# First attention layer: side work of a tile moved to earlier blocks, and three side banks given out anew

## The chip, the cores and the metric

The kernel runs on one NeuronCore of a Trainium2 chip. The metric is device time in microseconds (us) of one launch, as a median over runs; the kernel before takes 2586.37 us (three runs, 2585.43 to 2586.95). One further execution was recorded by the hardware profiler, and all durations below are from that one.

Five engines run side by side, each through its own list of instructions in order, and they wait for each other on semaphores: TensorE (PE; its weight loads are listed as PEld), VectorE (DVE), ScalarE (ACT), GpSimd (POOL) and SyncE (SP, which here only issues DMAs). TensorE writes to PSUM only, which has eight banks.

## The reference, cut to what matters

```python
x = X_embed                                   # (8, 512, 256) = 4096 rows of 256
x = x + attn_a(layernorm(x), ...)             # the layer that the change touches
x = x + ffn(layernorm(x), ...)
x = x + attn_b(layernorm(x), ...)
x = x + ffn(layernorm(x), ...)

def attn_a(X, ...):                           # 16 heads of 16
    Q, K, V = (X @ W + b  for each of q, k, v), reshaped to (N, 16, 512, 16)
    scores = (Q / 16) @ (K / 16).T
    A = softmax(scores, axis=2)               # over the axis of the queries
    Out = einsum('neab,neax->neax', A, V)     # V times the row sums of A
    return Out.reshape(N, L, 256) @ Wo + bo
```

The reshape takes 32 rows of the input as one head, so one tile of 128 input rows holds four complete heads of 512 by 512 scores, and the tiles don't depend on each other.

## The kernel before, in words

`build_attention_a` walks over 32 tiles of 128 rows. A tile is worked through in 16 blocks, s = 0 to 15. One block is one score matmul 128x512 on PE (`scores`, L574) into one of four PSUM banks `S`, one maximum on DVE over it (`maximum`, L471) and one exponential on ACT (`exp`, L399), which also gives the row's denominator. The score matmul of block n waits for the exponential of block n-4, since it needs that bank again. Every fourth block closes a group: DVE inverts the four denominators (`invert`, L476) and PE forms the weighted sums of the group (`row_sums`, L583, eight passes).

Beside these blocks each tile carries "side work" for its neighbours, and tables of numbers say behind which block each engine does it. While the blocks belong to tile i:

- SP loads the rows of tile i+3. DVE takes their mean and variance (`statistics`, L445 and L448, table entry `DVE_STATS`). POOL normalises them (`normalise`, L304, L307, L312).
- PE transposes the normalised rows of tile i+2 (`transpose_x`, L529, `PE_XT`), ACT copies the result to SBUF (`copy_xn_T`, L382, `ACT_XT`), PE projects it to q and k in two halves (`project_qk`, L538, `PE_QK`) and to v (`project_v`, L548, `PE_V`). DVE adds the biases (`add_qk`, L453, `DVE_QK`; `add_v`, L458, `DVE_V`).
- POOL splits q and k of tile i+2 into a high and a low part (`split`, two instructions L322 and two L329, output `parts`).
- PE transposes the parts of tile i+1, which POOL split one tile earlier, in four pieces (`transpose_parts`, L566, `PE_T`; called T0 to T3 below). ACT copies T0 and T2 (`copy_t`, L390, `ACT_T`), DVE copies T1 and T3 (`copy_t`, L465, `DVE_T`). When all four copies are there, SP moves the lower half to `k_T` by DMA (`move_k`); block 0 of the next tile waits for that DMA.
- Of older tiles: ACT copies the row sums of tile i-1 out (`copy_rs`, L406), they go through DRAM, POOL weighs v with them (`weigh`, L336 and L338); PE transposes the product of tile i-2 (`transpose_o`, L594), ACT copies it (`copy_o_T`, L412), PE multiplies by Wo (`output`, L600), DVE adds the residual (`add_residual`, L482).
- POOL also splits the expert weights that a later stage uses (`split_weights`, L347 and L349).

POOL's order within a tile is fixed by the code: `weigh`, `normalise(i+3)`, `split(i+2)`, `split_weights`. So `split(i+2)` can't begin before `normalise(i+3)` is done, and that waits for `statistics(i+3)` of DVE.

The side work shares three PSUM banks, `M[0]` to `M[2]`. Which user has which bank is set by `T_BANK`, `XT_BANK`, `QK_BANK`, `V_BANK`, `OT_BANK` and `WO_BANK`; a user waits until the bank's last user has been copied out, and these waits stand at the head of each PE function.

Of the kernel before, what the change touches and what calls it, by code (L numbers as in the profile page):

```python
# [16 lines left out]
TILES = T // P  # L17
# [16 lines left out]
def build_attention_a(nc, x_in, Wq, bq, Wk, bk, Wv, bv, Wo, bo, x_out, v_d, rs_d, slot_rows, ext_sb, ext_d,  # L34
# [15 lines left out]
    with ExitStack() as ctx:  # L50
# [77 lines left out]
        t_by_act = sem("t_by_act")  # L128
        t_by_dve = sem("t_by_dve")
# [15 lines left out]
        y_ready = sem("y_ready")  # L145
# [14 lines left out]
        def has(i, back):  # L160

            return not isinstance(i, int) or i >= back
# [3 lines left out]


        PE_R = {1: -2, 5: -1, 9: 0, 13: 1}
        PE_OT, PE_WO, PE_XT, PE_QK, PE_V = 0, 3, 5, (11, 13), 14
        PE_T = {6: 0, 7: 1, 9: 2, 10: 3}  # L170
        ACT_OT, ACT_RS, ACT_XT = 0, 3, 4
        ACT_T = {5: 0, 8: 2}
        DVE_INV = {3: -1, 7: 0, 11: 1, 15: 2}
        DVE_Y, DVE_STATS, DVE_QK, DVE_V = 4, 9, 13, 15
        DVE_T = {8: 1, 11: 3}

        @block.sync
        def _(sp):
# [192 lines left out]
            return qk_T[:, p, :, 4 * n:4 * n + 4, :].rearrange("p e c r -> p c e r")  # L371


        T_BANK = [0, 2, 0, 1]
        XT_BANK, QK_BANK, V_BANK, OT_BANK, WO_BANK = 1, 2, 0, 1, 1

        @block.scalar
        def _(act):
# [44 lines left out]
            def step(i, p, h):  # L423
                for s in range(16):
# [97 lines left out]
        def _(pe):  # L522
            def transpose_x(j, p):
                wait(pe, xn_ready, j + 1)

                wait(pe, y_ready, j - 3)
                wait(pe, xn_T_ready, j)
                for k in range(KD):
                    last = nc.tensor.transpose(M[XT_BANK][:, k * P:(k + 1) * P], xn[:, p, k * P:(k + 1) * P], ident[:])  # L529
                last.then_inc(xt_ps, 1)  # L530

            def project_qk(j, p, k):
                if k == 0:
                    wait(pe, xn_T_ready, j + 1)

                    wait(pe, t_by_dve, 2 * (j - 1) + 1 if not isinstance(j, int) or j >= 2 else 0)
                    wait(pe, qk_ready, j)
                product = nc.tensor.matmul(M[QK_BANK][:], xn_T[:, p, k, :], w_qkv[:, k, 0:2 * D],  # L538
                                           start=k == 0, stop=k == KD - 1)
                if k == KD - 1:  # L540
                    product.then_inc(qk_ps, 1)

            def project_v(j, p):

                wait(pe, t_by_act, 2 * j if not isinstance(j, int) or j >= 2 else 0)
                wait(pe, v_ready, j)
                for k in range(KD):
                    last = nc.tensor.matmul(M[V_BANK][:, 0:D], xn_T[:, p, k, :], w_qkv[:, k, 2 * D:3 * D],  # L548
                                            start=k == 0, stop=k == KD - 1)
                last.then_inc(v_ps, 1)  # L550

            def transpose_parts(j, p, n):
                wait(pe, parts_ready, 2 * (j + 1))
                start = isinstance(j, int) and j == 0

                if n == 0:
                    wait(pe, v_ready, j + 1 + start)
                elif n == 1:
                    wait(pe, qk_ready, j + 1 + start)
                elif n == 2:  # L560
                    wait(pe, t_by_act, 2 * j + 1)
                else:
                    wait(pe, xn_T_ready, j + 2)
                for c in range(4):

                    last = nc.tensor.transpose(M[T_BANK[n]][:, c * P:(c + 1) * P].bitcast(F32R),  # L566
                                               parts[:, p, 4 * n + c, :, :].rearrange("p a x -> p (a x)")
                                               .bitcast(F32R), ident_r[:])
                last.then_inc(t_ps, 1)
# [7 lines left out]
            def row_sums(i, group, g):  # L577

                wait(pe, inv_done, group + 1)
                if g == 0:  # L580
                    wait(pe, rs_copied, i)
                for e in range(4):
                    last = nc.tensor.matmul(RS[e * R:(e + 1) * R, :], inv[:, g, e:e + 1].broadcast_to([P, R]),  # L583
                                            e_t[:, g, e, :], start=g == 0, stop=g == 3)
                last.then_inc(rs_done, 1)

            def transpose_o(j, p):
                wait(pe, out_ready, j + 1)

                if isinstance(j, int) and j >= TILES - 2:  # L590
                    wait(pe, t_by_dve, 2 * (TILES + 1))
                    wait(pe, y_ready, j)
                for k in range(KD):
                    last = nc.tensor.transpose(M[OT_BANK][:, k * P:(k + 1) * P], o_t[:, p, k * P:(k + 1) * P], ident[:])  # L594
                last.then_inc(ot_ps, 1)
# [20 lines left out]
            def step(i, p, h):  # L616
                for s in range(16):
                    if s == 0:
                        wait(pe, k_T_moved[p], 8 * (i - p) + 16)
                    scores(i, p, s // 4, s % 4)  # L620
                    if s in PE_R and has(4 * i, -PE_R[s]):
                        g = PE_R[s] % 4
                        row_sums(i, 4 * i + PE_R[s], g)
                    if s == PE_OT and has(i, 2):
                        transpose_o(i - 2, p)
                    if s == PE_WO and has(i, 2):
                        output(i - 2, p)
                    if s == PE_XT:
                        transpose_x(i + 2, p)
                    if s in PE_T:  # L630
                        transpose_parts(i + 1, 1 - p, PE_T[s])
                    if s in PE_QK:
                        project_qk(i + 2, p, PE_QK.index(s))
                    if s == PE_V:
                        project_v(i + 2, p)
# [84 lines left out]
def build_attention_b(nc, x_in, W_qkv, b_qkv_d, W_out, b_out, x_out, ext_d):  # L720

    N = TILES
    with ExitStack() as ctx:
# [112 lines left out]
        PE_QK, PE_OUT, PE_XT, PE_WO, PE_OT, PE_V = 1, 3, 5, 6, 8, 10  # L836
        PE_T = {10: 0, 12: 1, 13: 2, 15: 3}
        PE_PV, ACT_O = 11, 12
        ACT_OUT, ACT_XT = 2, 3
        ACT_T = {9: 0, 12: 2, 14: 3}  # L840
        DVE_STATS, DVE_QK, DVE_Y, DVE_O, DVE_V, DVE_T1 = 1, 3, 7, 8, 10, 13
# [182 lines left out]
        def _(act):  # L1024
# [47 lines left out]
            def step(i, k):  # L1072
                for s in range(16):
# [8 lines left out]
                    if s == ACT_XT:  # L1082
                        copy_xn_T(i + AHEAD + 1, k + AHEAD + 1)
                    if s in ACT_T:
                        copy_t(i + AHEAD, k + AHEAD, ACT_T[s])

# [125 lines left out]
        def _(pe):  # L1212
# [130 lines left out]
            def step(i, k):  # L1343
                m = i + AHEAD
                for s in range(16):
# [11 lines left out]
                    if s == PE_V:  # L1357
                        project_v(m, k + AHEAD)
                    if s in PE_T:
                        transpose_parts(m, PE_T[s])  # L1360
                    if s == PE_XT:
# [834 lines left out]
```

## Time and profile before

| | |
|---|---|
| median of three runs | 2586.37 us |
| the profiled execution's own time | 2583.56 us |
| its span from the first to the last instruction | 2581.8 us |
| first attention layer, first to last score matmul | 39.1 to 558.5 us |
| one steady tile | 16.12 us |
| in that tile busy: PE, DVE, ACT, POOL | 14.46, 13.42, 13.20, 11.34 us |
| DMA queues in that tile | 0.73 busy, 199 GB/s |

The change touches the first attention layer alone, which is a fifth of the span; the rest belongs to the two feed-forward stages and the second attention layer. Where the page gives a busy share over the whole span (PE 89%, DVE 62%, ACT 52%, POOL 44%) it averages over all of these, so the tile is read by itself. The timeline merges neighbouring instructions of one group: its second column is their busy time and "x2" their number; "[1.27 <-DMA ...]" is idle time ahead of them and what ended it. PE's records overlap, since matmuls are pipelined; how long PE is held is read from one start to the next.

### The profile page before, as it was taken

Reading aid. Unit: us, or ns where it says so; the run is one execution under the profiler, and the core shown is the slowest. Engines: PE = TensorE matmul, PEld = TensorE weight load, DVE = VectorE, ACT = ScalarE, POOL = GpSimd, SP = SyncE. Lnnn points to the kernel's source line nnn. Section 1 sums busy time; section 2 is a strip of 40 time slices with the busy share of each in tenths; the row PEclk is TensorE's granted clock in tenths of the full one; section 3 lists DMA queues with packets and bytes.
Section 4 is the critical chain, followed back from the end, with each engine's and each line's share of the span. In section 5 each row is a group of like instructions: output and inputs, shape, how many; then the busy total and the mean of one; then the engine's idle time right before and its main releaser. Section 6 shows DMA issues by size and latency. Waiting matters only on the chain. (4 is left out here: it accounts for less than half of the span.)

```text
span 2581.8 us, 61321 instructions
## 1 busy us (share of the span) xinstructions
PE 2299.9 (89%) x17024; PEld 1740.0 (67%) x17025; DVE 1601.3 (62%) x3615; ACT 1348.6 (52%) x2961; POOL 1133.4 (44%) x1335
## 2 busy tenths in 40 slices
PE   5888888865999999995899999999996799999998
PEld 3444444432888888884677777777774588888886
DVE  4788888857444444444688887887886544444443
ACT  3788888854222222221678777777774322222222
POOL 4676766752661333335333333333332373333333
PEclk8999999987999999998899999999998899999999
DMA  4777777767332454334311111111114432444432
GB/s 119 189 196 196 196 196 195 195 172 289 116 115 58 109 135 100 51 53 119 90 40 45 45 45 37 44 45 42 45 45 174 181 120 92 95 100 96 99 50 44
DMA packets 225540, 282.20 MB, mean 109 GB/s; under 512 B 25250, under 2 KB 188834, under 8 KB 219170
## 3 DMA queue, kind: packets, MB, share of 16 engines
q1 hardware_dynamic: 178914, 226.35, 29.5%
q0 software_dynamic: 26880, 35.80, 8.3%
q10 hardware_dynamic: 19584, 17.97, 2.6%
q8 instruction: 91, 1.49, 0.3%
q14 instruction: 71, 0.58, 0.1%
HBM read 135.33 MB, written 110.11 MB: 95 GB/s over the span
## 5 line engine op out<-in xcount | busy, mean ns | idle before, releaser
L1130 DVE CUSTOM_DVE_ANT_0 ab_e_t<-ab_s,ab_toep 128x512 f32<-128x512 f32 x512 | 347.1, 689 | 129.8 <-PE ab_s L1284 127.7
L2024 DVE TENSOR_TENSOR f_hid_T_low<-f_h,f_hid_T_high 128x512 fp32r<-128x512 f32 x208 | 143.9, 692 | 450.3 <-ACT f_hid_T_high L1871 450.3
L1866 ACT ACTIVATE f_gate<-f_a 128x512 f32<-128x512 f32 x208 | 124.2, 597 | 550.5 <-PE f_a L2077 550.5
L399 ACT ACTIVATE aa_e_t<-aa_s,aa_neg_max 128x512 f32<-128x512 f32 x512 | 350.6, 704 | 85.4 <-DVE aa_neg_max L471 82.4
L1040 ACT ACTIVATE ab_e_t<-ab_e_t,ab_neg_max 128x512 f32<-128x512 f32 x512 | 363.5, 721 | 23.6 <-DVE ab_neg_max L1130 23.4
L471 DVE TENSOR_REDUCE aa_neg_max<-aa_s 128x1 f32<-128x512 f32 x512 | 335.2, 684 | 63.2 <-PE aa_s L574 59.7
L1292 PE MATMUL ab_et<-ab_ident_r,ab_e_t 128*128 128x128 f32 x2048 | 319.0, 279 | 21.5 <-DVE ab_e_T L1140 19.1
L574 PE MATMUL aa_s<-aa_qk_T,aa_k_T 128*128 128x512 f32 x512 | 251.0, 523 | 59.2 <-DMA aa_k_T<-aa_qk_T 45.0
L966 POOL TENSOR_SCALAR ab_parts<-ab_qk 128x512 fp32r<-128x512 f32 x68 | 100.6, 1496 | 445.8 <-DVE ab_qk L1108 445.7
L1292 PEld LDWEIGHTS ab_et<-ab_ident_r,ab_e_t 128*128 128x128 f32 x2048 | 231.1, 141 | 90.9 <-ACT ab_e_t L1040 41.7
L1284 PE MATMUL ab_s<-ab_k_T,ab_q_apart 128*128 128x512 f32 x512 | 247.2, 484 | 17.3 <-DMA ab_q_apart<-ab_q_T 8.6
L1049 ACT ACTIVATE ab_e_T<-ab_et 128x512 f32<-128x512 f32 x256 | 153.1, 598 | 137.3 <-PE ab_et L1292 137.3
L1839 POOL DMA_INDIRECT out_x<-f_y_t,f_idx_add x72 | 112.4, 1561 | 251.1 <-DVE f_y_t L2011 189.2
L1839 POOL DMA_INDIRECT after_f<-f_y_t,f_idx_add x72 | 112.4, 1561 | 246.6 <-DVE f_y_t L2011 164.7
L1860 ACT ACTIVATE f_x_T_high<-f_x 128x256 fp32r<-128x256 f32 x208 | 80.2, 386 | 219.7 <-PE f_x L2064 219.7
L574 PEld LDWEIGHTS aa_s<-aa_qk_T,aa_k_T 128*128 128x128 f32 x512 | 95.0, 191 | 139.1 <-ACT aa_e_t L399 88.5
L2077 PE MATMUL f_a<-f_w_up,f_x_T_high 128*128 x576 | 163.4, 405 | 22.4 <-issue 22.4
L1140 DVE COPY ab_e_T<-ab_et 128x512 f32<-128x512 f32 x256 | 175.5, 686 | 2.5 <-PE ab_et L1292 2.5
L2097 PE MATMUL f_y<-f_w_down,f_hid_T_high 128*128 x1152 | 173.0, 292 | 1.5 <-ACT f_hid_T_high L1871 1.5
L2077 PE MATMUL f_b<-f_w_up,f_x_T_high 128*128 x576 | 168.7, 414 | 0.0
L1816 POOL DMA_INDIRECT slot_rows<-f_x_t,f_idx x128 | 124.6, 973 | 75.1 <-POOL f_idx L1811 55.6
L2006 DVE TENSOR_TENSOR f_hid<-f_gate,f_b 128x512 f32<-128x512 f32 x208 | 143.1, 688 | 14.1 <-PE f_b L2077 2.6
(234 smaller groups left out, 5109.2 us busy)
## 6 DMA issues: line engine op xcount, KB each, us to landing
f_w_up<-experts_up SPq DMA_DIRECT2D x16, 2048.0 KB, 8.5
f_x_t<-slot_rows ACTq DMA_DIRECT2D x136, 129.0 KB, 2.2
aa_k_T<-aa_qk_T SPq DMA_DIRECT2D x33, 512.0 KB, 4.3
ab_q_apart<-ab_q_T SPq DMA_DIRECT2D x66, 256.0 KB, 3.8
slot_rows<-aa_blank SPq DMA_DIRECT2D x64, 258.0 KB, 3.6
experts_up<-aa_w_split SPq DMA_DIRECT2D x32, 512.0 KB, 3.7
f_w_down<-experts_down SPq DMA_DIRECT2D x16, 1024.0 KB, 11.5
aa_w_raw<-in_L_ffn_We SPq DMA_DIRECT2D x33, 256.0 KB, 4.3
```

Of the source, the lines that this page charges most:

```text
L399: nc.scalar.activation(e_t[:, g, e, :], S[e][:], ACT.Exp, bias=shift, scale=-1.0, accum_out=den[:, g, e:e + 1]).then_inc(exp_done, 1)
L471: nc.vector.tensor_reduce(neg_max[:, 4 * (g % 2) + e:4 * (g % 2) + e + 1], S[e][:], AX.X, ALU.min)\
L574: nc.tensor.matmul(S[e][:], k_T[:, p, e, g * P:(g + 1) * P], qk_T[:, p, e, :, :].rearrange("p c r -> p (c r)"), start=True, stop=True).the ...
L1040: nc.scalar.activation(e_t[:, q, :], e_t[:, q, :], ACT.Exp, bias=neg_max[:, q:q + 1], scale=-1.0)\
L1049: nc.scalar.activation(e_T[:, g % 2, s % 4, :, :], psum_heads(ET[0][:]), ACT.Copy).then_inc(et_by_act, 1)
L1130: nc.vector.tensor_tensor_reduce(out=e_t[:, s % 8, :], in0=S[(k * 16 + s) % 3][:], in1=toep[:, s, at:at + SEQ], scale=1.0, scalar=3.0e38, ...
L1140: nc.vector.tensor_copy(e_T[:, g % 2, s % 4, :, :], psum_heads(ET[1][:])).then_inc(et_by_dve, 1)
L1284: nc.tensor.matmul(S[(k * 16 + s) % 3][:], q_apart[:, k % 2, s, :], k_T[:, k // IB % 2, s // 2, :], start=True, stop=True).then_inc(s_done, 1)
L1292: last = nc.tensor.transpose(ET[s % 2][:, c * P:(c + 1) * P], e_t[:, s % 8, c * P:(c + 1) * P], ident[:])
L1839: pool.indirect_dma_start(out=x_out[:, :], in_=y_t[:, r % 2, :], in_offset=None, compute_op=ALU.add, out_offset=bass.IndirectOffsetOnAxis( ...
L2077: last = nc.tensor.matmul(out[p][:], x_T_parts[values_part][:, p, k, :], w, start=values_part + w_part + k == 0, stop=values_part == 1 and ...
L2097: last = nc.tensor.matmul(Y[p][:, 0:D], hid_T_parts[values_part][:, p, k, :], w, start=values_part + w_part + k == 0, stop=values_part == ...
```

## The change

The tables of block numbers and banks get new values, the transposes of x go ahead of those of o within a block, and the waits at the heads of the PE functions are those of the new users of each bank. No instruction on data is added or removed.

```diff
-        PE_OT, PE_WO, PE_XT, PE_QK, PE_V = 0, 3, 5, (11, 13), 14
-        PE_T = {6: 0, 7: 1, 9: 2, 10: 3}
-        ACT_OT, ACT_RS, ACT_XT = 0, 3, 4
-        ACT_T = {5: 0, 8: 2}
+        PE_XT, PE_OT, PE_WO, PE_QK, PE_V = 0, 1, 4, (8, 10), 11
+        PE_T = {2: 0, 3: 1, 6: 2, 7: 3}
+        ACT_XT, ACT_OT, ACT_RS = 0, 1, 4
+        ACT_T = {2: 0, 6: 2}
         DVE_INV = {3: -1, 7: 0, 11: 1, 15: 2}
-        DVE_Y, DVE_STATS, DVE_QK, DVE_V = 4, 9, 13, 15
-        DVE_T = {8: 1, 11: 3}
+        DVE_Y, DVE_STATS, DVE_QK, DVE_V = 5, 13, 10, 11
+        DVE_T = {3: 1, 7: 3}
...
-        T_BANK = [0, 2, 0, 1]
-        XT_BANK, QK_BANK, V_BANK, OT_BANK, WO_BANK = 1, 2, 0, 1, 1
+        T_BANK = [2, 1, 2, 1]
+        XT_BANK, QK_BANK, V_BANK, OT_BANK, WO_BANK = 1, 2, 0, 0, 0
...
             def project_qk(j, p, k):
                 if k == 0:
                     wait(pe, xn_T_ready, j + 1)
-                    wait(pe, t_by_dve, 2 * (j - 1) + 1 if not isinstance(j, int) or j >= 2 else 0)
+                    wait(pe, t_by_act, 2 * j if not isinstance(j, int) or j >= 2 else 0)
                     wait(pe, qk_ready, j)
...
```

The entry `DVE_STATS` goes the other way, from block 9 to block 13. The other waits change as follows: `transpose_x` waits for the DVE copies of the last tile instead of `y_ready`, `project_v` for `y_ready` instead of the ACT copies, `transpose_o` for `v_ready` and `y_ready`, and T0, T1 and T3 for the last user of their new bank. The instructions of POOL and SP and their order are the same in both kernels.

In the loop, PE's list between the second score block's side work and T0/T1 reads as follows before (s0 to s3 are the score banks, m0 to m2 the side banks; L529 is the transpose of x, L566 that of the parts, L594 that of o, L583 the row sums; ISA and REGISTER_ALU rows carry waits or loop registers).

```order
L24 REGISTER_ALU [waits aa_y_ready,aa_xn_ready]
L529 MATMUL aa_m1<-aa_ident,aa_xn 128x128 [waits aa_xn_T_ready]
L529 MATMUL aa_m1<-aa_ident,aa_xn 128x128
L24 REGISTER_ALU
L574 MATMUL aa_s2<-aa_qk_T,aa_k_T 128x512 [waits aa_exp_done]
L24 REGISTER_ALU
L566 MATMUL aa_m0<-aa_ident_r,aa_parts 128x128 [waits aa_v_ready,aa_parts_ready]
L566 MATMUL aa_m0<-aa_ident_r,aa_parts 128x128 x3
L24 REGISTER_ALU
L574 MATMUL aa_s3<-aa_qk_T,aa_k_T 128x512 [waits aa_exp_done]
L566 MATMUL aa_m2<-aa_ident_r,aa_parts 128x128 [waits aa_qk_ready,aa_parts_ready]
```

That is block 6 of the tile (the second use of bank s2). After the change T0 stands at block 2 (the line numbers of the PE functions are one higher there).

```order
L24 REGISTER_ALU [waits aa_v_ready,aa_out_ready]
L594 MATMUL aa_m0<-aa_ident,aa_o_t 128x128 [waits aa_y_ready]
L594 MATMUL aa_m0<-aa_ident,aa_o_t 128x128
L24 REGISTER_ALU
L575 MATMUL aa_s2<-aa_qk_T,aa_k_T 128x512 [waits aa_exp_done]
L24 REGISTER_ALU
L567 MATMUL aa_m2<-aa_ident_r,aa_parts 128x128 [waits aa_qk_ready,aa_parts_ready]
L567 MATMUL aa_m2<-aa_ident_r,aa_parts 128x128 x3
L575 MATMUL aa_s3<-aa_qk_T,aa_k_T 128x512 [waits aa_exp_done]
L567 MATMUL aa_m1<-aa_ident_r,aa_parts 128x128 [waits aa_xn_T_ready,aa_parts_ready]
```

T0's wait for `parts_ready` moved four blocks ahead, and so did T1's; the score matmuls of blocks 3 and on now stand behind it.

On DVE, the statistics stood before at block 9, four blocks ahead of `add_qk` (L453, not in this piece).

```order
L465 CAST aa_qk_T<-aa_m2 128x4x4x32 [waits aa_k_T_moved1]
L24 REGISTER_ALU
L471 TENSOR_REDUCE aa_neg_max<-aa_s1 128x1 [waits aa_s_done]
L24 ISA
L24 REGISTER_ALU [waits aa_x_loaded1]
L445 BN_STATS aa_stats<-aa_x_t 128x6 [waits aa_mv_done]
L24 REGISTER_ALU
L448 BN_AGGR aa_mean_var<-aa_stats 128x2 [waits aa_stats_done,aa_xn_ready]
```

After the change they stand at block 13, three blocks behind `add_qk` (L453 at block 10).

```order
L476 RECIPROCAL aa_inv<-aa_den 128x4 [waits aa_exp_done]
L24 ISA [waits aa_v_ps]
L458 TENSOR_TENSOR aa_v_t<-aa_m0,aa_b_qkv 128x256 [waits aa_v_stored0]
L24 REGISTER_ALU
L471 TENSOR_REDUCE aa_neg_max<-aa_s0 128x1 [waits aa_s_done]
L24 REGISTER_ALU
L471 TENSOR_REDUCE aa_neg_max<-aa_s1 128x1 [waits aa_s_done]
L24 REGISTER_ALU
L445 BN_STATS aa_stats<-aa_x_t 128x6 [waits aa_mv_done,aa_x_loaded1]
L24 REGISTER_ALU
L448 BN_AGGR aa_mean_var<-aa_stats 128x2 [waits aa_stats_done,aa_xn_ready]
```

So the order of the two producers that POOL waits for is turned round: the statistics came first, now `add_qk` does.

The first half of the q and k projection on PE stands after the change at block 8 and waits for the ACT copies of T0 and T2.

```order
L575 MATMUL aa_s0<-aa_qk_T,aa_k_T 128x512 [waits aa_exp_done]
L539 MATMUL aa_m2<-aa_w_qkv,aa_xn_T 128x512 [waits aa_qk_ready,aa_t_by_act,aa_xn_T_ready]
L24 REGISTER_ALU
L575 MATMUL aa_s1<-aa_qk_T,aa_k_T 128x512 [waits aa_exp_done]
L24 REGISTER_ALU
L584 MATMUL aa_rs<-aa_e_t,aa_inv 32x512 [waits aa_rs_copied,aa_inv_done]
L584 MATMUL aa_rs<-aa_e_t,aa_inv 32x512 x3
```

Before, it stood at block 11 and waited in that place for DVE's copy of T1.

```order
L574 MATMUL aa_s3<-aa_qk_T,aa_k_T 128x512 [waits aa_exp_done]
L538 MATMUL aa_m2<-aa_w_qkv,aa_xn_T 128x512 [waits aa_qk_ready,aa_t_by_dve,aa_xn_T_ready]
L24 REGISTER_ALU
L574 MATMUL aa_s0<-aa_qk_T,aa_k_T 128x512 [waits aa_exp_done]
L24 REGISTER_ALU
L574 MATMUL aa_s1<-aa_qk_T,aa_k_T 128x512 [waits aa_exp_done]
L24 REGISTER_ALU
L583 MATMUL aa_rs<-aa_e_t,aa_inv 32x512 [waits aa_inv_done]
```

The bank of the projection (m2) is the same; its last user changed from T1 to T2, which is copied behind the exponential of block 6.

## Rows read from the trace of the kernel before

**Rows 1.** Waits, 120 to 540 us: total us, times, longest us.

```profile
PE aa_s L574 <- DMA aa_k_T<-aa_qk_T: 32.7, 26, 1.3
POOL aa_parts L322 <- DVE aa_qk L453: 25.0, 26, 1.1
```

**Rows 2.** Busy time by stretch: PE, PEld, DVE, ACT, POOL, clock, DMA.

```profile
252.04:268.16 16.12, 14.46 (x80) 7.35 (x81) 13.42 (x27) 13.20 (x38) 11.34 (x12) 1.00 0.73 199
88.40:91.80 3.40, 3.40 (x13) 1.12 (x14) 1.38 (x2) 1.72 (x5) 3.40 (x4) 0.50 1.00 355
```

**Rows 3.** Timeline of PE in one tile: start us, busy us.

```profile
253.92 0.73 PE L574 MATMUL aa_s<-aa_qk_T,aa_k_T 128*128 128x512 f32 x2
254.49 1.13 PE L600 MATMUL aa_m<-aa_w_o,aa_o_T 128*128 128x256 f32 x4
255.26 0.81 PE L574 MATMUL aa_s<-aa_qk_T,aa_k_T 128*128 128x512 f32 x2
256.01 1.06 PE L583 MATMUL aa_rs<-aa_e_t,aa_inv 128*32 128x512 f32 x8
257.00 0.44 PE L529 MATMUL aa_m<-aa_ident,aa_xn 128*128 128x128 f32 x2
...
257.52 0.46 PE L566 MATMUL aa_m<-aa_ident_r,aa_parts 128*128 128x128 f32 x4
257.81 0.46 PE L574 MATMUL aa_s<-aa_qk_T,aa_k_T 128*128 128x512 f32 x1
...
264.50 1.12 PE L538 MATMUL aa_m<-aa_w_qkv,aa_xn_T 128*128 128x512 f32 x2
```

**Rows 4.** Timeline of DVE in that tile.

```profile
254.45 1.29 DVE L471 TENSOR_REDUCE aa_neg_max<-aa_s 128x1 f32<-128x512 f32 x2 [0.59 <-PE aa_s L574]
...
260.79 0.42 DVE L445 BATCH_NORM_STATS2 aa_stats<-aa_x_t 128x6 f32<-128x256 f32 x1
261.34 0.18 DVE L448 BATCH_NORM_AGGREGATE aa_mean_var<-aa_stats 128x2 f32<-128x6 f32 x1
...
262.98 0.66 DVE L465 CAST aa_qk_T<-aa_m 128x512 fp32r<-128x512 f32 x1
263.56 1.28 DVE L471 TENSOR_REDUCE aa_neg_max<-aa_s 128x1 f32<-128x512 f32 x2
265.75 0.69 DVE L453 TENSOR_TENSOR aa_qk<-aa_m,aa_b_qkv 128x512 f32<-128x512 f32 x1 [0.92 <-PE aa_m L538]
...
267.68 0.39 DVE L458 TENSOR_TENSOR aa_v_t<-aa_m,aa_b_qkv 128x256 f32<-128x256 f32 x1
```

**Rows 5.** Timeline of POOL in that tile.

```profile
263.52 0.22 POOL L304 TENSOR_SCALAR aa_rstd<-aa_mean_var 128x1 f32<-128x1 f32 x1
...
264.60 1.23 POOL L312 TENSOR_SCALAR aa_xn<-aa_x_t,aa_mean_var,aa_rstd 128x256 f32<-128x256 f32 x1 [0.21 <-POOL aa_rstd L307]
266.68 2.96 POOL L322 TENSOR_SCALAR aa_parts<-aa_qk 128x512 fp32r<-128x512 f32 x2 [0.85 <-DVE aa_qk L453]
269.60 2.53 POOL L329 TENSOR_TENSOR aa_parts<-aa_qk,aa_parts 128x512 fp32r<-128x512 f32 x2
```

**Rows 6.** Timeline of ACT in that tile.

```profile
255.18 0.69 ACT L399 ACTIVATE aa_e_t<-aa_s,aa_neg_max 128x512 f32<-128x512 f32 x1
...
261.68 0.64 ACT L390 ACTIVATE aa_qk_T<-aa_m 128x512 fp32r<-128x512 f32 x1
```

**Rows 7.** Timeline of PE, 86 to 104 us, a tile that began late.

```profile
88.26 0.70 PE L574 MATMUL aa_s<-aa_qk_T,aa_k_T 128*128 128x512 f32 x1 [2.24 <-DMA aa_k_T<-aa_qk_T]
...
89.75 1.94 PE L583 MATMUL aa_rs<-aa_e_t,aa_inv 128*32 128x512 f32 x8
```

**Rows 8.** Timelines ahead of the first tile and in it: PE and POOL.

```profile
31.70 0.87 PE L566 MATMUL aa_m<-aa_ident_r,aa_parts 128*128 128x128 f32 x8 [2.03 <-POOL aa_parts L329]
48.41 0.22 POOL L304 TENSOR_SCALAR aa_rstd<-aa_mean_var 128x1 f32<-128x1 f32 x1 [8.97 <-DVE aa_mean_var L448]
```

More of the change, by code:

```diff
@@ L524, in transpose_x @@
                 wait(pe, xn_ready, j + 1)
-                wait(pe, y_ready, j - 3)
+                if not isinstance(j, int) or j >= 2:
+                    wait(pe, t_by_dve, 2 * (j - 1))
                 wait(pe, xn_T_ready, j)
@@ L543, in project_v @@
             def project_v(j, p):
-                wait(pe, t_by_act, 2 * j if not isinstance(j, int) or j >= 2 else 0)
+                wait(pe, y_ready, j - 3)
                 wait(pe, v_ready, j)
@@ L556, in transpose_parts @@
                 if n == 0:
-                    wait(pe, v_ready, j + 1 + start)
+                    wait(pe, qk_ready, j + 1 + start)
                 elif n == 1:
-                    wait(pe, qk_ready, j + 1 + start)
+                    wait(pe, xn_T_ready, j + 2)
                 elif n == 2:
@@ L562, in transpose_parts @@
                 else:
-                    wait(pe, xn_T_ready, j + 2)
+                    wait(pe, t_by_dve, 2 * j + 1)
                 for c in range(4):
@@ L588, in transpose_o @@
                 wait(pe, out_ready, j + 1)
-                if isinstance(j, int) and j >= TILES - 2:
-                    wait(pe, t_by_dve, 2 * (TILES + 1))
-                    wait(pe, y_ready, j)
+                wait(pe, v_ready, min(j + 4, TILES + 2) if isinstance(j, int) else j + 4)
+                wait(pe, y_ready, j)
                 for k in range(KD):
@@ L623, in step @@
                         row_sums(i, 4 * i + PE_R[s], g)
+                    if s == PE_XT:
+                        transpose_x(i + 2, p)
                     if s == PE_OT and has(i, 2):
@@ L627, in step @@
                         output(i - 2, p)
-                    if s == PE_XT:
-                        transpose_x(i + 2, p)
                     if s in PE_T:
```

## The prediction

> **What bounds the kernel now.** The change touches one layer, so I read one steady tile of it. Its row by stretch comes first [rows 2]: 16.12 us, in which no engine is full (PE 14.46, DVE 13.42, ACT 13.20, POOL 11.34). A chain with waits sets the period, then. The waits name it [rows 1]: 26 times out of 26 tiles PE's first score matmul stood still for the DMA into `k_T`, 32.7 us in all or 1.26 per tile. That DMA goes out when DVE has copied T3 at block 11 (it starts at 262.98 and holds DVE until the next maximum at 263.56 [rows 4]); so the loop is: block 0, eleven blocks, copy of T3, DMA, block 0 of the next tile. POOL has room: it waited 25.0 us for `add_qk` in those tiles, 0.96 each, before each split [rows 1, 5].
>
> **What the change takes away.** T3 is copied at block 7 instead of block 11. Four blocks and the copies between them are over 3 us, so `k_T` is in place before block 0 asks, and the 1.26 us go. If nothing else became late, 31 tile changes would give 31 x 1.26 = 39 us.
>
> **What it makes late.** T0 of tile i+1 moves from block 6 to block 2 and needs POOL's split of that tile. I follow POOL's order, which is unchanged: normalise, then split. Normalising now waits for statistics at block 13. That the two waits are real is to be seen where they happened already: ahead of the first tile PE stood 2.03 us for the split, and in the first tile POOL stood 8.97 us for the statistics [rows 8]. The POOL chain costs, from row to row [rows 5]: normalise 263.52 to 264.60 + 1.23 = 265.83, so 2.3 us; split 266.68 to 269.60 + 2.53 = 272.13, so 5.45 us. Before, statistics ended at 261.34 + 0.18 = 261.52 and T0 ran at 257.52 + 16.12 = 273.64 [rows 3, 4], so 12.1 us were there for a chain of 7.8. After, from the end of block 13 to T0 at block 2 lie five blocks of some 0.6 to 0.8 us, about 4 us, for 0.73 (statistics, 260.79 to 261.52) + 2.3 + 5.45 = 8.5 us. T0 can't be ready; PE works in order, so the score matmuls of blocks 3 to 15 wait behind it, and block 13 with its statistics behind those. This closes a loop over a whole tile.
>
> **The length of that loop**, from T0 = 0, in us. PE: a transposition group or a score holds PE 0.3 (257.52 to 257.81; two scores 253.92 to 254.49), the output projection 0.77 (254.49 to 255.26), score to row sums 0.4 (255.26 to 256.01 for two), row sums 1.0 (256.01 to 257.00) [rows 3]. So T0, score 3, T1, score 4 end at 1.2, output 2.0, score 5 and on to row sums 2.4, score 6 at 3.4. Its maximum starts 0.53 later (253.92 to 254.45) and its exponential 0.73 after that (to 255.18) [rows 3, 4, 6]: 4.7; ACT also has the exponentials 3 to 5 and two copies to do, so I take 4.9. Behind this exponential (0.69) ACT copies T2 (0.64) [rows 6]: done at 6.3, seen at 6.4. The first half of the q and k projection stands at block 8 of PE and now waits for just that copy, since it needs T2's bank; before, it waited for T1's copy. So PE goes on only at 6.4: half a projection 0.5, score 9 at 6.9, row sums 7.3 to 8.3, score 10, second half at 8.6. `add_qk` starts 1.25 after that half (264.50 to 265.75 [rows 3, 4]): 9.85. From there DVE runs through: `add_qk` 0.69, maximum 0.64, `add_v` 0.39, two maxima 1.28, statistics 0.73 [rows 4] end at 13.6. POOL: normalise 13.7 to 16.0, split to 21.45, T0 again at 21.5. The period goes from 16.12 to 21.5, and 31 of these loops lie between the first tile and the last: 31 x 5.38 = 167 us.
>
> **The clock.** PE will stand still twice per tile. Block 0's score needs exponential 12: its maximum starts at 9.85 + 0.69 + 0.64 + 0.39 = 11.6, so the score runs at about 13.2, and the transposes of x behind it need the normalised rows at 16.0: 2.5 us idle. Then come some 2.2 us of work (score, row sums, transposes of o, score) and 3.3 us idle until T0. One tile of before shows what follows a pause of this kind: after 2.24 us idle the granted clock read 0.50 (the 1.2 GHz level) for 3.40 us and row sums took 1.94 instead of 1.06 us [rows 2, 3, 7], while the 1.26 us pauses of the steady tile left it at 1.00. I expect one such spell behind each pause for T0. In 3.40 us PE then does 1.7 us of work less, and it falls into the 3.4 us up to score 6, which lie on the loop: +1.7 us per tile, 53 us. The bounds are 0 (the clock stays at 1.00) and all PE parts of the loop at half: 3.4 + 0.5 + 1.0 + 0.4 = 5.3 us, 164 us. I take 1.7, the size that the row shows. The Trainium skill ("TensorE: Matmul & The Clock Gate", section "Why this matters for your kernels") says that a long enough idle stretch between bursts of matmuls puts the engine back to its lower level; this trace agrees, with the 0.50 behind 2.24 us, and by it the 53 us would come in.
>
> **Edits that I cost at nothing.** New banks for T0, T1, T3, o and Wo: their last users are copied out blocks earlier, and T2's wait for the copy of T0 and T3's for the copy of T1 end before the next score could run, since that needs a later exponential. If that cover failed it would be 0.3 to 0.6 us per tile, inside the bounds. The output projection keeps three blocks to the copy ahead of it. `add_qk` no longer stands behind a row sum; its 0.92 us of waiting [rows 4] shrinks, which is in the walk. The order of DMAs on SP and POOL is the same; `k_T` goes out at about 7 and is there before 13.
>
> **The sum.** The profiled execution took 2583.56 us on its own (span 2581.8), 2.8 below the median of the three runs. 2583.56 + 167 + 53 = 2803 us.
>
> **Rivals.**
> Full clock: the loop holds, the clock doesn't fall: 2750 us. For it: before, 26 pauses of 1.26 us cost no clock. Against: both new pauses are longer than the one that did.
> Shorter loop: the wait for T2's copy and the row sums hide, and DVE runs through from score 3 to block 13: 0.85 + 11 maxima of 0.64 + two copies of 0.6 + 0.69 + two additions of 0.39 = 10.5, statistics 11.3, split ends at 19.1, T0 at 19.2. 31 x 3.1 = 95, so 2679 us. Against: PE's order puts score 9 behind the copy.
> Faster: POOL is ready in time after all, and the period falls by the wait for `k_T`, to 2544 us; if DVE's 13.42 us per tile became the bound it would be 2500. It decides from the point where POOL's split ends before block 2, which asks for some 4.5 us that rows 5 don't give; for it speaks only POOL's 4.8 us of free time per tile. The Trainium skill ("Perfetto Trace Analysis", section "Identifying the Most-Contended Engine") takes the engine with the highest occupancy as the bound; POOL has the lowest here, so by that rule the period would go towards DVE's and the kernel gets faster. This trace speaks against it even for before: the period was set by a wait while no engine was full.
> No effect: the loops change places and the period stays near 16.1; nothing in the rows would make them equal.
>
> **How the numbers follow.** Forecast with one spell of low clock 0.52, full clock 0.25, shorter loop 0.13, faster 0.06, no effect 0.02, and 0.02 for a clock that stays low nearly throughout (2583.56 + 167 + 164 = 2915). The range 2690 to 2880 holds the first two with their bounds up to two thirds of the way to 2915, and leaves out the rest. About 0.2% (5 us) is what can be told from no change here: faster 0.06, same 0.02, slower 0.92.
>
> **What would show it.** In the changed profile the waits of PE for `k_T` are gone; PE waits instead at T0 for POOL's L329 (some 3.3 us per tile) and at the transposes of x for L312 (2.5 us), the first projection half waits for ACT's L390, and POOL waits for the DVE statistics (L448) in each tile, not for `add_qk`. The steady tile is 21 to 24 us. The clock row shows 0.5 spells in most tiles. I am wrong if T0 shows no wait for POOL; on the clock if a steady tile has 1.00 throughout; on the walk if the first projection half doesn't wait.

## The result and the profile after

The changed kernel takes 2791.84 us (median of four runs, 2787.98 to 2798.9) against 2586.66 us before: 1.0796 times as long, 95% interval 1.0772 to 1.082. Its profiled execution took 2787.98 us, 204.4 us more than the one that the prediction was made against. The prediction was 2803 us, within 2690 to 2880.

All of the 204 us lies in the layer that was touched. The distance from one normalisation on POOL to the next (the starts of L304 in its timeline) is the period of a tile; there are 32 of them, from the start ahead of the first tile to the one in the last tile. Before, they took 523.96 us together (31.73 to 555.69), 16.37 each; after, 728.05 us (32.17 to 760.22), 22.75 each. The difference is 204.1 us.

First the waits of the changed kernel from 120 to 700 us (total us, times, longest us), which answer to [rows 1]:

```profile
POOL aa_rstd L304 <- DVE aa_mean_var L448: 99.0, 26, 4.0
PE aa_m L530 <- POOL aa_xn L312: 63.5, 26, 2.5
PE aa_m L567 <- POOL aa_parts L329: 46.1, 26, 2.5
PE aa_m L539 <- issue: 25.2, 25, 1.1
DVE aa_qk L453 <- PE aa_m L539: 6.5, 25, 0.3
```

PE's wait for `k_T` and POOL's for `add_qk` are not among them. In their place PE stands 2.44 us per tile (63.5 / 26) at the transposes of x and 1.77 us (46.1 / 26) at T0, both for POOL, and POOL stands 3.8 us for the statistics. In the list of the whole layer one wait of PE for `k_T` is left, 5.2 us ahead of the first tile.

The timeline of PE in one tile (start us, busy us, idle before and its releaser), which answers to [rows 3]:

```profile
400.93 0.43 PE L530 MATMUL aa_m<-aa_ident,aa_xn 128*128 128x128 f32 x2 [2.50 <-POOL aa_xn L312]
401.12 0.57 PE L575 MATMUL aa_s<-aa_qk_T,aa_k_T 128*128 128x512 f32 x1
401.62 1.93 PE L584 MATMUL aa_rs<-aa_e_t,aa_inv 128*32 128x512 f32 x8
...
406.27 0.54 PE L567 MATMUL aa_m<-aa_ident_r,aa_parts 128*128 128x128 f32 x4 [1.67 <-POOL aa_parts L329]
...
412.48 1.10 PE L539 MATMUL aa_m<-aa_w_qkv,aa_xn_T 128*128 128x512 f32 x2 [1.04 <-issue]
...
415.07 1.02 PE L539 MATMUL aa_m<-aa_w_qkv,aa_xn_T 128*128 128x512 f32 x2
```

The timelines of ACT, DVE and POOL in that tile, which answer to [rows 4 to 6]:

```profile
411.77 0.60 ACT L390 ACTIVATE aa_qk_T<-aa_m 128x512 fp32r<-128x512 f32 x1
...
416.22 0.69 DVE L453 TENSOR_TENSOR aa_qk<-aa_m,aa_b_qkv 128x512 f32<-128x512 f32 x1 [0.26 <-PE aa_m L539]
...
419.56 0.18 DVE L448 BATCH_NORM_AGGREGATE aa_mean_var<-aa_stats 128x2 f32<-128x6 f32 x1
...
403.71 2.50 POOL L329 TENSOR_TENSOR aa_parts<-aa_qk,aa_parts 128x512 fp32r<-128x512 f32 x2
...
414.73 0.73 POOL L336 TENSOR_TENSOR aa_xb<-aa_x_p,aa_b_o 128x256 f32<-128x256 f32 x1 [5.77 <-DMA aa_rs_t<-a_row_sums]
...
419.90 0.22 POOL L304 TENSOR_SCALAR aa_rstd<-aa_mean_var 128x1 f32<-128x1 f32 x1 [3.87 <-DVE aa_mean_var L448]
```

This is the loop that the prediction walked, station by station: T0 at 406.27, T2's copy by ACT at 411.77, behind it the first half of the q and k projection at 412.48 (the profile puts PE's pause there down to "issue" and names no copy; e9 below tries it), the second at 415.07, `add_qk` at 416.22, the statistics done at 419.74, POOL's normalisation at 419.90, and its split frees the next T0. POOL's 5.77 us of waiting for the row sums in the middle is slack.

That tile has a period of 21.50 us. Others are longer. The busy time by stretch (PE, PEld, DVE, ACT, POOL, clock, DMA), which answers to [rows 2]: two tiles of different length, then stretches of 3.40 us in them, then the low stretch of the second tile in full, three stretches of a third tile, and last the long one.

```profile
399.00:420.50 21.50, 16.22 (x80) 7.59 (x80) 13.46 (x28) 14.11 (x38) 11.34 (x12) 0.92 0.53 141
289.57:313.68 24.11, 18.62 (x80) 8.85 (x81) 13.55 (x27) 14.23 (x37) 11.35 (x12) 0.78 0.49 131
400.93:404.33 3.40, 3.40 (x14) 1.17 (x14) 0.69 (x1) 1.29 (x5) 3.40 (x3) 0.56 0.88 148
406.27:409.67 3.40, 3.40 (x23) 2.08 (x23) 2.51 (x6) 1.83 (x4) 2.54 (x2) 1.00 0.00 0
289.57:292.97 3.40, 3.40 (x14) 2.85 (x15) 1.95 (x4) 1.38 (x3) 2.55 (x2) 0.50 0.00 0
285.40:295.40 10.00, 7.53 (x30) 4.00 (x26) 3.74 (x8) 4.09 (x10) 6.72 (x6) 0.50 0.20 32
422.00:425.20 3.20, 2.88 (x11) 0.81 (x11) 0.69 (x1) 1.67 (x5) 3.12 (x3) 0.50 1.04 208
425.40:428.60 3.20, 1.29 (x10) 0.91 (x10) 0.69 (x1) 1.29 (x4) 3.14 (x3) 1.00 0.10 34
428.80:432.00 3.20, 3.20 (x12) 2.07 (x15) 2.07 (x5) 1.83 (x5) 1.70 (x1) 0.50 0.00 0
120.00:700.00 580.00, 443.30 (x2029) 209.09 (x2028) 343.57 (x688) 361.07 (x943) 291.54 (x284) 0.85 0.52 140
```

In the 21.50 us tile the low clock (0.56) follows the pause for the transposes of x. It stretches the row sums to 1.93 us, and PE then waits that much less for T0, so it costs nothing; behind T0 the clock is 1.00. In the 24.11 us tile the low clock began behind the same pause (PE went on at 284.08, the clock fell at about 285.3), but it was still at 0.50 when T0 was let go at 289.57, and stayed there to 295.5: the first 6 us behind T0, on the loop, ran at the lower level. PE's rows of that tile:

```profile
284.68 1.37 PE L584 MATMUL aa_rs<-aa_e_t,aa_inv 128*32 128x512 f32 x8
...
289.57 0.75 PE L567 MATMUL aa_m<-aa_ident_r,aa_parts 128*128 128x128 f32 x4 [2.47 <-POOL aa_parts L329]
...
291.69 1.91 PE L600 MATMUL aa_m<-aa_w_o,aa_o_T 128*128 128x256 f32 x4
...
293.96 1.83 PE L584 MATMUL aa_rs<-aa_e_t,aa_inv 128*32 128x512 f32 x8
```

The third tile, with T0 at 427.82, had the low clock behind both pauses, with 1.00 between them. From 100 us on, the granted clock in short stretches shows these three kinds and no other, and each begins with a fall at the pause for the transposes, from 0.7 us before PE went on to 1.2 us after. Of 29 tiles counted from T0, 9 ran behind T0 at 1.00 and took 21.54 to 21.56 us to the next T0, 11 had a second low stretch there (22.98 to 23.17 us), and in 9 the first one went on behind T0 (23.22 to 24.13 us). What decides between the three was not followed.

So the 204 us fall into two parts. Of the 32 periods 10 are at 21.5 to 21.7 us, 16 at 22.7 to 23.3 and 6 at 23.9 to 24.2. Had all been 21.5, the growth would be 32 x (21.50 - 16.37) = 164 us; what they are above it adds up to 40 us. Experiments tell whether the first part is the loop and the second the clock.

### The profile page after: what moved, and what is told of

Same layout as the page of the kernel before. It is cut to its first block and busy times, and to the rows that moved or that the text cites. A ratio compares the mean times of both kernels' runs of the same rounds, so it can differ in the third digit from the quotient of the medians.

```text
span 2786.3 us, 61379 instructions
## 1 busy us (share of the span) xinstructions
PE 2395.0 (86%) x17024; PEld 1769.6 (64%) x17025; DVE 1604.2 (58%) x3615; ACT 1377.9 (49%) x2961; POOL 1132.0 (41%) x1335
## 5 line engine op out<-in xcount | busy, mean ns | idle before, releaser
L471 DVE TENSOR_REDUCE aa_neg_max<-aa_s 128x1 f32<-128x512 f32 x512 | 341.5, 685 | 281.9 <-PE aa_s L575 281.9
L1292 PE MATMUL ab_et<-ab_ident_r,ab_e_t 128*128 128x128 f32 x2048 | 318.6, 278 | 21.5 <-DVE ab_e_T L1140 19.0
L575 PE MATMUL aa_s<-aa_qk_T,aa_k_T 128*128 128x512 f32 x512 | 284.3, 577 | 7.4 <-DMA aa_k_T<-aa_qk_T 5.2
L575 PEld LDWEIGHTS aa_s<-aa_qk_T,aa_k_T 128*128 128x128 f32 x512 | 104.9, 210 | 130.2 <-issue 66.6
L584 PE MATMUL aa_rs<-aa_e_t,aa_inv 128*32 128x512 f32 x1024 | 171.4, 749 | 0.0
```

The costliest lines, as they stand in the source:

```text
L471: nc.vector.tensor_reduce(neg_max[:, 4 * (g % 2) + e:4 * (g % 2) + e + 1], S[e][:], AX.X, ALU.min)\
L575: nc.tensor.matmul(S[e][:], k_T[:, p, e, g * P:(g + 1) * P], qk_T[:, p, e, :, :].rearrange("p c r -> p (c r)"), start=True, stop=True).the ...
L1292: last = nc.tensor.transpose(ET[s % 2][:, c * P:(c + 1) * P], e_t[:, s % 8, c * P:(c + 1) * P], ident[:])
```

## The experiments

Each was timed beside the kernel before on the same chip (its median there was between 2585.88 and 2588.28 us).

### The statistics alone: e1 and e2

e1 takes the statistics back in the changed kernel; e2 moves them forward in the kernel before.

```diff
 # e1, from after
-        DVE_Y, DVE_STATS, DVE_QK, DVE_V = 5, 13, 10, 11
+        DVE_Y, DVE_STATS, DVE_QK, DVE_V = 5, 9, 10, 11
 # e2, from before
-        DVE_Y, DVE_STATS, DVE_QK, DVE_V = 4, 9, 13, 15
+        DVE_Y, DVE_STATS, DVE_QK, DVE_V = 4, 13, 13, 15
```

Expected of e1:

> The changed kernel with the statistics put back to block 9 (all else as changed). Theory (a loop T0, block 13, statistics, normalise, split, T0): normalising no longer waits for block 13; it then waits for weigh, which ends 9.8 us after T0 in the changed trace (406.27 to 416.04). Normalise 2.3 and split 5.45 more give a loop of 17.6 us at full clock, against 21.5: 31 x (17.6 - 16.3) over the kernel before, 2627 us, up to 2690 if the clock still falls in the pauses. PE's wait for the normalised x goes; the wait for the split at T0 stays, shorter. Rival 1 (the place of T0 alone is at fault, the statistics don't matter): 2785 to 2800. Rival 2 (the statistics alone are at fault): 2550 to 2590, not slower than before.

Expected of e2:

> The kernel before with only the statistics moved from block 9 to block 13. Theory (two moves from both ends close the loop): statistics end at about 265.6 in the tile of the trace of before, normalise 268.0, split 273.5, and T0 stands at block 6, 273.6: just in time, 2586 to 2605 us. Rival (statistics alone are at fault): 31 x 3 us or more, 2680 and up.

e1 took 2651.16 us (ratio to before 1.0238, 1.0215 to 1.0261), e2 2587.33 us (1.0001, 0.9991 to 1.0011). Waits, of PE in e1 from 120 us on, then of POOL and PE in e2, 120 to 540 us:

```profile
PE aa_m L567 <- POOL aa_parts L329: 46.9, 27, 1.9
PE aa_m L539 <- issue: 26.9, 27, 1.0
```

```profile
POOL aa_rstd L304 <- DVE aa_mean_var L448: 58.8, 25, 2.5
PE aa_s L574 <- DMA aa_k_T<-aa_qk_T: 33.0, 26, 1.3
```

In e1 the wait for the normalised rows has gone and T0's has stayed: the loop is shorter, from `add_qk` straight to the split, and its shorter periods are 17.5 to 17.8 us instead of 21.50 (11 of the 32 are 19.1 to 19.4). So 140.7 of the 205 us hang on the place of the statistics (2791.84 - 2651.16), the clock's share in them included. Yet in e2 the same late statistics cost nothing, though POOL waits 2.35 us for them in each tile: with T0 at block 6 its split still comes in time, and the old bound, `k_T`, stands. The late statistics are dear only together with the early T0; the early T0, with all the rest of the change, is dear even without them (e1 is 64.5 us slower than before).

### The POOL chain made longer: e3 and e4

One more tensor_tensor like those of L329 in each split, 1.26 us, into a buffer that nobody reads; in e3 in the changed kernel, in e4 in the one before.

```diff
+                    if m == 0:
+                        wait(pool, spare_done, j)
+                        nc.gpsimd.tensor_tensor(spare..., src, parts..., ALU.subtract).then_inc(spare_done, 1)
```

Expected of e3:

> The changed kernel with one more L329 per split (its result goes to a spare buffer, 1.26 us of POOL). Theory (POOL's split lies on the loop of each tile): +1.26 us in each of 31 tiles, +39 us: 2831, give or take 12 for the clock. Rival (POOL only shows waits, and the period is set by DVE, ACT or a DMA): POOL has over 10 us of free time per tile, so no change, 2792.

Expected of e4:

> The kernel before with the same additional L329. Theory: before, the split ends some 1.5 us ahead of T0, so 1.26 us fit: 2586 to 2592. Rival (POOL's split is on the path in both kernels): +39 us, 2625.

e3 took 2849.55 us (1.1008, 1.0988 to 1.1028), 58 us more than the changed kernel; e4 2589.94 us (1.0012, 1.0002 to 1.0021), some 3 us more than the kernel before. POOL's chain is on the loop after the change and was not before it. The size missed: 39 us were expected and 58 came. The stretch of 120 to 700 us in e3 has the clock at 0.83 (0.85 in the changed kernel) and T0's pause is 68.8 us in 23 tiles; whether the clock took the other 19 us, e12 below tells.

### The clock held up: e5

Ten extra score matmuls ahead of the wait for the normalised rows and ten ahead of T0's wait for the split. Their results are written over.

```diff
+            def filler(p, bank, count):
+                for _ in range(count):
+                    nc.tensor.matmul(M[bank][:], k_T[:, p, 0, 0:P], qk_T[:, p, 0, :, :]..., start=True, stop=True)
...
+                filler(p, XT_BANK, 10)
                 wait(pe, xn_ready, j + 1)
...
+                filler(1 - p, T_BANK[0], 10)
                 wait(pe, parts_ready, 2 * (j + 1))
```

> The changed kernel with ten score matmuls 128x512 more on PE ahead of the wait for the normalised x and ten more ahead of the wait for the split at T0, whose results nobody reads: PE works where it stood still. 20 x 0.22 us at full clock is 4.4 us of PE per tile, all inside the two pauses (2.5 and 1.7 to 3.0 us). Theory (periods above 21.5 us are the lower clock behind the pauses): the granted clock stays at 1.00 and all periods are 21.5: 31 x 1.25 = 39 us less, 2753 us. Rival (the clock is not what lengthens them): 2785 to 2800, periods of 21.5 to 24 as before; if the matmuls don't fit into the pauses, up to 2830.

It took 2753.94 us (1.064, 1.062 to 1.066), 37.9 us less than without the extra work. Busy time by stretch in e5, to be held against the same stretch above; its PE timeline at one run of extra matmuls and at the T0 behind the next; PE's waits from 120 to 700 us:

```profile
120.00:700.00 580.00, 522.77 (x2699) 294.19 (x2698) 362.90 (x728) 378.35 (x998) 306.25 (x296) 1.00 0.55 147
```

```profile
403.38 2.46 PE L525 MATMUL aa_m<-aa_qk_T,aa_k_T 128*128 128x512 f32 x10
...
408.04 2.44 PE L525 MATMUL aa_m<-aa_qk_T,aa_k_T 128*128 128x512 f32 x10
411.45 0.54 PE L578 MATMUL aa_m<-aa_ident_r,aa_parts 128*128 128x128 f32 x4 [0.98 <-POOL aa_parts L329]
```

```profile
PE aa_m L546 <- issue: 27.2, 27, 1.0
PE aa_m L578 <- POOL aa_parts L329: 26.4, 27, 1.0
```

The clock is 1.00 throughout, and from the third on every period lies between 21.42 and 21.54 us. So the loop is 21.5 us at full clock, and the rest of the changed kernel's period is the clock. The first period of e5 is 28.70 us, 7 us over the loop, which is why its gain of 33.6 us in the spans (2786.3 to 2752.7) is less than the 40 us counted above.

### T2's copy on the loop: e9 and e10

The walk lets the first projection half go when ACT has copied T2. e9 puts T2 and its copy one block earlier; e10 does it with the extra matmuls of e5.

```diff
-        PE_T = {2: 0, 3: 1, 6: 2, 7: 3}
+        PE_T = {2: 0, 3: 1, 5: 2, 7: 3}
-        ACT_T = {2: 0, 6: 2}
+        ACT_T = {2: 0, 5: 2}
```

> The kernel after, with T2 transposed and copied at block 5 instead of block 6, and nothing else. This tries the step of the walk by which ACT's copy of T2 lets the first half of the q and k projection go. If that step lies on the loop, the copy stands ahead of one exponential instead of behind it, ends 0.66 us earlier (411.11 instead of 411.77 in the tile read), and the period falls by 0.5 to 0.7 us: 31 times that is 15 to 22 us, 2768 to 2777 us; PE's pause ahead of the first half falls from 1.0 to 0.4 us. Rival (the shorter loop): DVE runs through from score 3 to the statistics and the wait for the copy is slack; then the time stays at 2785 to 2799 us.

e9 took 2781.5 us (1.076, 1.0736 to 1.0784), 10 us less than the changed kernel: between the two forecasts. PE's waits, 120 to 700 us:

```profile
PE aa_m L567 <- POOL aa_parts L329: 64.0, 26, 3.2
PE aa_m L530 <- POOL aa_xn L312: 63.6, 26, 2.5
PE aa_m L539 <- issue: 8.9, 25, 0.4
```

The pause ahead of the projection fell from 1.01 to 0.36 us, as the step says, and the shortest periods from 21.50 to 20.82. But only 4 of the 32 are that short now (10 in the changed kernel), and the sum of the 32 fell only from 728.05 to 723.27 us: T0's pauses have grown from 46.1 to 64.0 us. That led to e10:

> e9 and e5 together: the kernel after with T2 transposed and copied at block 5, and with the ten extra score matmuls ahead of the wait for the normalised rows and the ten ahead of T0's wait for the split, which keep TensorE at work through its pauses (their results are written over). e9 shortened the period of its full-clock tiles from 21.50 to 20.82 us, but its time fell only by 10 us of the 21 that 31 periods make. Theory: the clock took the rest, since T0's pause grew (64.0 us of waiting in 26 tiles instead of 46.1). With the clock held, the whole 31 x 0.67 = 21 us must then show against e5: 2753.94 - 21 = 2733 us, between 2728 and 2738, and every period is 20.8. Rival: the gain of e9 was lost elsewhere than in the clock: 2743 to 2754 us.

e10 took 2737.51 us (1.0574, 1.0556 to 1.0593), 16.4 us under e5. From the third on every period lies between 20.75 and 20.86 us, and the 32 together took 673.63 us in the profiled execution against 695.18 in e5: the 21 us are there in the layer (the few that are missing in the medians lie outside of it and were not followed). The step is on the loop with its whole length, and in e9 the clock took back half of its gain or more.

### The longer chain with the clock held: e11 and e12

> e3 and e5 together: the kernel after with one more tensor_tensor on POOL in each split (1.26 us, into a buffer that nobody reads), and with the extra score matmuls that keep TensorE at work in its pauses. e3 cost 58 us where 31 x 1.26 = 39 were expected. Theory: POOL's chain lies on the loop with its full length and the other 19 us are the clock, since the pauses grew by 1.26 us; then with the clock held 2753.94 + 39 = 2793 us, between 2787 and 2799, and every period is 22.76. Rival: the split delays more than itself (its DMA or the weighing behind it): 2805 to 2815 us.

e11 took 2830.42 us (1.0944, 1.0925 to 1.0962): a miss of the theory's number, above the rival's too. Of every four periods one is 22.73 us, as the theory has it, and three are 24.2 to 24.3. The ten extra matmuls didn't fill the pause any longer, so e12 has fourteen ahead of T0:

```diff
-                        filler(1 - p, T_BANK[0], 10)
+                        filler(1 - p, T_BANK[0], 14)
```

> e11 with fourteen extra score matmuls ahead of T0's wait instead of ten. In e11 the period was 22.73 us in one tile of four and 24.2 to 24.3 in the others, the clock of the stretch 0.95, and T0 still stood up to 2.2 us for POOL behind the ten extra matmuls (2.45 us). Theory: these remaining pauses let the clock fall; with four more (1.0 us) they are 1.2 us, the clock stays at 1.00, every period is 22.75 and the time is 2753.94 + 39 = 2793 us, between 2785 and 2801. Rival: the longer periods of e11 come from POOL's extra operation itself (its buffer, or the weighing behind it): they stay, and the time stays at 2825 to 2835 us.

e12 took 2799.5 us (1.0819, 1.0799 to 1.084), and from the third on every period is between 22.67 and 22.79 us. PE's wait for POOL's split and the stretch from 120 to 700 us, of e11, then of e12:

```profile
PE aa_m L585 <- POOL aa_parts L336: 52.6, 24, 2.2
120.00:700.00 580.00, 498.93 (x2434) 283.50 (x2432) 329.18 (x657) 342.48 (x900) 302.43 (x288) 0.95 0.49 132
```

```profile
PE aa_m L585 <- POOL aa_parts L336: 33.1, 25, 1.3
120.00:700.00 580.00, 517.38 (x2653) 296.53 (x2651) 345.25 (x693) 358.13 (x946) 317.89 (x303) 1.00 0.51 139
```

Pauses of 2.2 us let the clock fall in three tiles of four (0.95 over the stretch), pauses of 1.3 us in none. With the clock held the longer split costs 22.76 - 21.52 = 1.24 us per tile, all of its 1.26: the surplus of e3 goes when the clock is held. The time itself is 45.6 us above that of e5 where 39 were expected; 40.9 of them lie in the 32 periods, 2.1 of these in the first one, and the rest outside the layer was not followed.

### Other orders from the kernel before: e6, e7 and e8

e7 moves T0 to T3, their copies and the statistics one block earlier and nothing else. e6 is a new order: T0 at block 3, the projection at blocks 8 and 10 as in the change, but the statistics at block 7, the transposes of x at block 2 and the output side late in the tile. e8 is e6 with the row sums one block later.

```diff
 # e7, from before
+        PE_T = {5: 0, 6: 1, 8: 2, 9: 3}
+        ACT_T = {4: 0, 7: 2}
+        DVE_STATS = 8; DVE_T = {7: 1, 10: 3}
 # e6, from before
+        PE_OT, PE_WO, PE_XT, PE_QK, PE_V = 10, 13, 2, (8, 10), 11
+        PE_T = {3: 0, 4: 1, 6: 2, 7: 3}
+        ACT_OT, ACT_RS, ACT_XT = 9, 4, 1
+        ACT_T = {2: 0, 5: 2}
+        DVE_Y, DVE_STATS, DVE_QK, DVE_V = 14, 7, 11, 12
+        DVE_T = {5: 1, 8: 3}
+        # POOL weighs behind the split; SP stores y behind v
 # e8, from e6
+        PE_R = {2: -2, 6: -1, 10: 0, 14: 1}; ACT_RS = 5
```

Expected of e7:

> The kernel before with T0 to T3, their copies and the statistics one block earlier, all else as before. Theory: T0 is 0.8 us earlier, inside the 1.5 us by which the split was ahead, and T3 is copied some 0.6 to 0.9 us earlier, so half of the 1.26 us wait for k_T goes: 31 x 0.7 = 22 us, 2565 (2555 to 2580). Rival (any move forward makes PE wait for POOL): not faster than 2587.

e7 took 2585.26 us (1.0000, 0.9989 to 1.0011): a miss. PE's waits in it, 120 to 540 us:

```profile
PE aa_rs L583 <- DVE aa_inv L476: 13.2, 26, 0.5
PE aa_s L574 <- DMA aa_k_T<-aa_qk_T: 10.0, 26, 0.5
PE aa_m L566 <- ACT aa_qk_T L390: 6.9, 26, 0.3
```

The wait for `k_T` fell from 1.26 to 0.38 us per tile and the period stayed at 16.2: in the place of the 0.88 us stand new waits for DVE's inverse (0.51) and for the copy of T0 (0.27). So two thirds of the wait named in [rows 1] went, and nothing came of it.

Expected of e6:

> A new arrangement from the kernel before, which moves T3 forward but keeps room for POOL's chain: x at block 2, T0 to T3 at 3, 4, 6, 7, q and k at 8 and 10, v at 11, o and Wo behind these at 10 and 13, statistics at 7; POOL normalises and splits before it weighs; SP stores y after it moves k_T. Theory: the split waits for add_qk alone (some 10.5 us into the tile) and ends at 16, T0 at block 3 needs it at the period + 2.5, so POOL allows a period of 13.5; T3 copied at block 8 and the DMA (4.3 us) allow 13 to 14; DVE is busy 13.4. Period 14 to 15 us, 2587 - 31 x 1.3 to 2.3: 2515 to 2547. Rival (moving T0 ahead of block 6 costs whatever POOL does): slower than 2587.

e6 took 2552.78 us (0.9862, 0.9844 to 0.9879): 34 us faster than the kernel before and 239 faster than the changed one, but over its range. The period is 15.03 us. PE's first wait in it, 120 to 540 us:

```profile
PE aa_rs L583 <- DVE aa_inv L476: 28.6, 26, 1.1
```

Expected of e8:

> The rearranged order again (e6), but each group of row sums stands one block later in PE's order (blocks 2, 6, 10, 14 instead of 1, 5, 9, 13), and ACT's copy of the finished sums with it (block 5 instead of 4). Theory: in e6 the period of 15.0 us was held up by PE's row sums at block 1, which waited 1.06 us in each of 26 tiles for DVE's inverse at block 15; one block later that inverse is there, the wait goes, and the period falls by 0.5 to 1.0 us: 31 times that is 15 to 31 us off the 2552.78 of e6, so 2520 to 2540 us. Rival: that wait was slack of PE, and the period of e6 was set by the chain from exponential to maximum to exponential through DVE and ACT; then the time stays at 2545 to 2560 and the wait turns up elsewhere.

e8 took 2556.01 us (0.9879, 0.9861 to 0.9897), with the same period of 15.04. PE's first wait there:

```profile
PE aa_m L566 <- POOL aa_parts L329: 15.3, 26, 0.6
```

The wait for the inverse was slack; removed, it turned up in part as one for POOL. What sets the 15.0 us is not settled: from 120 to 480 us of e8 PE is busy 342.47 of 360 us (14.3 of 15.0), ACT 324.12 and DVE 320.52 (13.5 and 13.4), and beside short waits between score, maximum and exponential POOL waits 2.0 us per tile for `add_qk`. What e6 does show is an order with T0 at block 3 and the projection at blocks 8 and 10, as early as in the change or nearly so, that is faster than the kernel before; its statistics stand at block 7, and POOL splits before it weighs.

## Why the prediction was right, and where not

**The wait for `k_T`.** It went, as said. Its 39 us never became visible, since another loop took over; the prediction said so.

**What became late.** Right in place and kind: T0 waits for POOL's L329, the transposes of x for L312, POOL for L448, in every steady tile. The fourth sign, the first projection half waiting for ACT's L390, is not named by the profile ("issue"); the pause stands right behind that copy, and e9 shortened it by moving the copy.

**The length of the loop.** From T0 = 0, the walk had the first projection half at 6.4 us, the second at 8.6, `add_qk` at 9.85, the statistics done at 13.6, normalisation at 13.7 and T0 again at 21.5. The tile above has 6.21, 8.80, 9.95, 13.47, 13.63 and, with T0 of the next tile at 427.82, 21.55. e5 has 21.5 in every steady tile; e10 shows the copy of T2 as one of its links, e12 POOL's split as another, e1 the statistics as a third. The rival of the shorter loop (19.2 us) falls with that. Two small errors of the product cancel, by luck: the walk counted 31 periods where 32 grew, and took 16.12 us, the tile read, for a mean of 16.37. 167 us were predicted, 164 came.

**The clock.** Here a term of the sum was mis-sized. The mechanism is as written, a stretch near 0.50 behind a pause, and e5 shows it by taking it away. But it was priced at one spell behind each T0, 1.7 us per tile and 53 us in all; it was 1.25 us per tile and 40 us. The step that failed is "I expect one such spell behind each pause for T0". In each of the 29 tiles from 100 us on the clock fell already at the pause for the transposes of x, ahead of work that had time to spare, and what it cost there shortened the pause at T0. Behind T0 it was then at 1.00 in 9 tiles, at no cost; low again in 11, for the 3.4 us of the forecast, which cost some 1.5 us; and low still in 9, for 4.0 to 6.0 us more, which cost 1.7 to 2.6 us. So the forecast spell is the middle one of three cases; that the mean came as near to it as it did, with a case at no cost and a dearer one beside it, is luck. The pause at T0 was forecast at 3.3 us and measured 1.77; in e5, without the spell ahead of it, 2.44 us of extra matmuls and 0.98 us of pause make 3.4. The pause of the transposes was forecast at 2.5 and measured 2.44. Of the difference between 2803 and the profiled 2787.98 some 13 us are from this term and 3 from the length of the loop. The sentence on the clock in the forecast's last part (0.5 spells in most tiles) holds; the full-clock rival's 2750 us is what e5 has, 2753.94, where the pauses are filled.

The Trainium skill ("TensorE: Matmul & The Clock Gate", section "Why this matters for your kernels") advises against idle gaps between bursts of matmuls, since they throw the engine back to its lower level. The runs agree: with the pauses filled, which were no longer than 2.5 us, the clock of the stretch rose from 0.85 to 1.00 and the time fell by 37.9 us.

**Edits at nothing.** No wait for a new bank shows in PE's steady tiles; no run here moves the banks alone. (The banks that changed are those of T0, T1, T2, o and Wo; T3 kept its own and got a new last user, so "new bank" fits T2 and not T3.) `add_qk` still waits 0.26 us for PE (0.92 before), which was in the walk. The copy ahead of the output projection and the DMA of `k_T` don't appear as waits of PE in the steady tiles.

**The rival of a faster kernel.** It was to be decided by POOL's split ending ahead of block 2, and in the steady tiles the split never did: POOL's 10 us of waiting per tile, 3.8 for the statistics and the rest for the row sums, lie where they don't help. The Trainium skill ("Perfetto Trace Analysis", section "Identifying the Most-Contended Engine") takes the engine with the highest occupancy as the bottleneck. The runs disagree here: POOL has the lowest, 11.34 of 21.50 us, and yet 1.26 us more on it cost 1.24 us per tile at full clock (e12 against e5).

## What to carry to other kernels

When an instruction that waits moves forward in an engine's order, walk the whole ring back to itself: the producer's producer included, in each engine's order, with durations from the trace. If the ring has no slack, its length is the new period, whatever the busy shares say, and here the length of such a walk was good to 0.1 us, its stations to 0.2. Don't price a wait that goes at its length until you know what is late next, as e7 shows; and price TensorE's clock by where the slow stretch lands, not by how many pauses there are.

## What the runs showed of the hardware

The same program took tiles of about 21.5, 23.1 and 23.9 us in turn. From the 15th on the periods run 21.48, 23.09, 21.50, 23.04, 21.49, 23.29, 23.12, 23.92 us, and then the same eight again to within 0.03. In all of them the granted clock fell to 0.50 at the first of the two pauses; they differ in whether it was back at 1.00 when PE went on behind the second, fell again there, or had stayed low. The prediction had one spell in each, behind the second.

Work that computes nothing made the kernel faster: twenty extra matmuls in each tile (2.46 us of PE for ten) took 37.9 us off. Pauses that stayed at 0.98 us (e5) and 1.3 us (e12) left the clock at 1.00 in all steady tiles; pauses of 2.2 us (e11) did in one tile of four.

A gain can be eaten by the clock: moving T2 shortened the loop by 0.67 us per tile, but made T0's pauses longer, and of the 21 us that this makes only 10 arrived in the time (5 in the profiled layer).
